# Forming the queries through W^T W and splitting the retention weights inside the attention loop

## The chip, the cores and the metric

One core of one Trainium2 chip runs the whole layer in one launch. The metric is device microseconds of that core; of a kernel's runs the median is shown. Engines that matter here: TensorE (matmuls and transposes), VectorE, ScalarE, GpSimd, and SyncE, whose queue issues the loads.

## The reference, cut to what matters

The layer is a cross-attention, a retention layer and a mixture of eight experts, each with a residual. The change lies in the cross-attention; the retention only receives its five weights from there.

```python
def xattn(ix, iother, W, b):                  # ix: layernorm(x), 2 x 512 x 512; iother: ctx, 2 x 8192 x 512
    ex = einsum('bld,ed->ble', ix, W) + b
    eother = einsum('bld,ed->ble', iother, W) + b
    scores = einsum('bld,bmd->blm', ex, eother)
    return einsum('blm,bmd->bld', softmax(scores), iother)
# x = x + xattn(layernorm(x), ctx); then retention with Wq, Wk, Wv, Wg, Wo; then the experts
```

The kernel never forms eother. A score is ex . (W c + b) = (W^T ex) . c + ex . b, so it forms "queries" q = W^T ex, multiplies them with the raw context, and adds the number ex . b of each row (the tile `ex_b`).

## The kernel before, in words

All products keep near-fp32 precision by splitting each operand into a high and a low f16 half; `three` (L70) issues the three matmuls hi.hi, hi.lo, lo.hi. A 512 x 512 matrix is four blocks of 128 partitions (KD = 4); 512 columns are one matmul. ScalarE makes the high half (a conversion), VectorE the low half (a subtraction), so each split is ScalarE, then VectorE, then TensorE.

There is no scheduler: each engine's program is written out by hand in order, and semaphores are waited for in place. An engine that waits holds everything behind it in its own order.

The front, up to the attention loop, goes as follows. SyncE loads x of batch 0 in four pieces (`x_in0` to `x_in3`), the identity, W transposed (`wxt`), x of batch 1 in one piece (`x_in4`), W (`wxn`), the bias, and two context chunks, each as `ctx_t` (transposed) and `ctx_n`. VectorE normalises x (`norm_stats` L127, `norm_scale`, `norm_apply` L151), TensorE transposes it (`norm_turn` L160) into one of the banks `LN_BANKS`, ScalarE and VectorE make `xt_hi` (L166) and `xt_lo` (L171). For each batch TensorE then makes ex (48 matmuls, L612), ScalarE adds the bias (L387) and splits off the high half (L392), VectorE the low half (L479); TensorE makes q (48 matmuls, L625), ScalarE and VectorE split it (L399, L487); and 48 matmuls of one column give ex . b (L633). Between the two batches ScalarE and VectorE split the first context chunk (`t_high` L354, `t_low` L450, `n_high` L362, `n_low` L456).

GpSimd meanwhile clears the accumulator (L326, tile XN) and splits the five retention weights, each 128 x 2048: scale (L336), cast (L338), subtract (L340). Weights 0 and 1 are loaded by SyncE into the two buffers `raw_w` once W^T and W have left them (L310); 2 to 4 by GpSimd itself (L344). Weights 3 and 4 overwrite the halves of W^T and W, so GpSimd waits for the last matmul of the front (L330).

The attention loop runs over 128 units, a unit being 128 queries against 512 context rows: per context chunk 4 units (LT), 8 per pair of chunks, 8 pairs per batch. It is a software pipeline of slots (j = -2 to 7 for pair 0, which is written out, then a hardware loop). In slot j TensorE makes the scores of unit j+2, transposes the probabilities of unit j+1 (L660), and multiplies those of unit j with the context (12 + 4 + 12 instructions). VectorE in its slot: accumulate the unit before (L558, L563), one piece each of `t_low` and `n_low` for the next chunk, the maximum of the scores and three small steps (L575 to L583), the low half of the transposed probabilities (L589). ScalarE: a piece each of `t_high` and `n_high`, the high half of the transposed probabilities (L418), two exponentials (L426, L429). TensorE's scores wait for the maximum chain two slots later through `prob`; SyncE loads chunk n+2 when the four halves of chunk n are done (L311 to L315).

Of the kernel before, what the change touches and what calls it, by code (L numbers as in the profile page):

```python
# [15 lines left out]
F16 = mybir.dt.float16  # L16
# [180 lines left out]
def cross_attention(nc, t, s, arena):  # L197
# [17 lines left out]
    ext_hi = again.take([KD, SEQ], F16)  # L215
    ext_lo = again.take([KD, SEQ], F16)
    arena.at = max(arena.at, again.at)
    ext = arena.take([2, SEQ])
# [3 lines left out]
    xb_lo = arena.take([KD], F16)  # L222
    ex_b = arena.take([TILES])
# [9 lines left out]
    LN_BANKS = (tp[0], tp[1], tp[6], tp[7])  # L233
# [42 lines left out]
    with ExitStack() as ctx:  # L276
        names = NORM_SEMS + [
            "x_in0", "x_in1", "x_in2", "x_in3", "x_in4", "wxt_in", "wxn_in", "xb_in",
            "ident_in", "raw_in0", "raw_in1", "raw_late0", "raw_late1",
            "wx_hi", "wx_lo", "xb_s", "xb_h", "xb_l", "ex_psum", "ex", "ex_hi", "ex_lo",  # L280
            "q_psum", "q_hi", "q_lo", "exb_psum", "exb", "init", "acc_init", "w_s", "w_h", "w_l",
# [7 lines left out]
        def _(sp):  # L289
            for n in batch_tiles(0):  # L290
                sp.dma_start(X[:, n, :], t["x"][:, n, :]).then_inc(sem[f"x_in{n}"], 16)
            sp.dma_start(s["ident"][:, :], t["ident"]).then_inc(sem["ident_in"], 16)
            sp.dma_start(raw_w[:, 0, :, :], t["wxt"]).then_inc(sem["wxt_in"], 16)
            sp.dma_start(X[:, LT:TILES, :], t["x"][:, LT:TILES, :]).then_inc(sem[f"x_in{LT}"], 16)
            sp.dma_start(raw_w[:, 1, :, :], t["wxn"]).then_inc(sem["wxn_in"], 16)
# [7 lines left out]
            def chunk(i, parity):  # L303
                sp.dma_start(ctx_t[:, parity, :, :], rows("ctx_t", i)).then_inc(sem[f"ct_in{parity}"], 16)
                sp.dma_start(ctx_n[:, parity, :, :], rows("ctx_n", i)).then_inc(sem[f"cn_in{parity}"], 16)
            chunk(0, 0)
            chunk(1, 1)
            for n in range(2):
                sp.wait_ge(sem["wx_lo"], KD * (n + 1))
                sp.dma_start(raw_w[:, n, :, :], t["w5"][n]).then_inc(sem[f"raw_in{n}"], 16)  # L310
            with sp.Fori(1, PAIRS) as i:  # L311
                for parity in range(2):
                    for part in ("ct_hi", "ct_lo", "cn_hi", "cn_lo"):
                        sp.wait_ge(sem[part], (2 * i + parity - 1) * KD)
                    chunk(2 * i + parity, parity)  # L315
# [6 lines left out]
        @block.gpsimd  # L322
        def _(pool):
            pool.memset(zeros, 0.0).then_inc(sem["zero"], 1)
            pool.wait_ge(sem["xt_psum"], TILES)
            pool.memset(acc[:, :, :], 0.0).then_inc(sem["acc_init"], 1)  # L326

            for n in range(N_W):
                if n == 3:
                    pool.wait_ge(sem["exb_psum"], BATCH)  # L330
                raw = raw_w[:, n % 2, :, :]
                if n < 2:
                    pool.wait_ge(sem[f"raw_in{n}"], 16)
                else:
                    pool.wait_ge(sem[f"raw_late{n % 2}"], 16 * (n // 2))
                pool.tensor_scalar(raw, raw, W_SCALE, None, ALU.mult).then_inc(sem["w_s"], 1)  # L336
                pool.wait_ge(sem["w_s"], n + 1)
                pool.tensor_copy(s["w_hi"][:, n, :, :], raw).then_inc(sem["w_h"], 1)  # L338
                pool.wait_ge(sem["w_h"], n + 1)
                pool.tensor_tensor(s["w_lo"][:, n, :, :], raw, s["w_hi"][:, n, :, :], ALU.subtract)\  # L340
                    .then_inc(sem["w_l"], 1)
                if n + 2 < N_W:
                    pool.wait_ge(sem["w_l"], n + 1)
                    pool.dma_start(raw, t["w5"][n + 2]).then_inc(sem[f"raw_late{n % 2}"], 16)  # L344

        @block.scalar
        def _(act):
# [17 lines left out]
            def w_high(n, name):  # L365
                act.wait_ge(sem[name], 16)
                for k in range(KD):
                    act.activation(s["w_hi"][:, 3 + n, k, :], raw_w[:, n, k, :], ACT.Copy, scale=W_SCALE)\
                       .then_inc(sem["wx_hi"], 1)
            norm_root(act, s, sem, batch_tiles(0), 0)  # L370
            for i in (0, 1):
                norm_high(act, s, LN_BANKS, sem, i, i)
            w_high(0, "wxt_in")
            for i in (2, 3):
                norm_high(act, s, LN_BANKS, sem, i, i)
            norm_root(act, s, sem, batch_tiles(1), 1)
            w_high(1, "wxn_in")
# [4 lines left out]
            for b in range(BATCH):  # L382
                for e in range(KD):
                    n = b * KD + e
                    act.wait_ge(sem["ex_psum"], n + 1)
                    wait(act, sem["ex_lo"], n - 1)
                    act.activation(ext[:, n % 2, :], bank[2 + n % 2][:, :], ACT.Identity,  # L387
                                   bias=xb[:, e:e + 1], scale=1 / W_SCALE).then_inc(sem["ex"], 1)
                    act.wait_ge(sem["ex"], n + 1)
                    if b and e == 0:  # L390
                        act.wait_ge(sem["exb_psum"], b)
                    act.activation(ext_hi[:, e, :], ext[:, n % 2, :], ACT.Copy).then_inc(sem["ex_hi"], 1)  # L392
                if b == 0:
                    for i in batch_tiles(1):
                        norm_high(act, s, LN_BANKS, sem, i, i)
                for d in range(KD):
                    n = b * KD + d
                    act.wait_ge(sem["q_psum"], n + 1)
                    act.activation(qt_hi[:, d, b * SEQ:(b + 1) * SEQ], bank[4 + n % 2][:, :], ACT.Copy,  # L399
                                   scale=1 / W_SCALE).then_inc(sem["q_hi"], 1)  # L400
                if b == 0:
                    for k in range(KD):
                        t_high(0, k, k, 0)
                    for k in range(KD):
                        n_high(0, k, k, 0)
            act.wait_ge(sem["init"], 2)

            def slot(i, j):
                if within(i, j + 2 + LT):
                    t_high(*split_piece(i, j + 2))  # L410
# [28 lines left out]
        def _(dve):  # L439
            def w_low(n):  # L440
                for k in range(KD):
                    dve.wait_ge(sem["wx_hi"], n * KD + k + 1)
                    dve.scalar_tensor_tensor(out=s["w_lo"][:, 3 + n, k, :], in0=raw_w[:, n, k, :],
                                             scalar=W_SCALE, in1=s["w_hi"][:, 3 + n, k, :],
                                             op0=ALU.mult, op1=ALU.subtract).then_inc(sem["wx_lo"], 1)
# [12 lines left out]

            for i in batch_tiles(0):
                dve.wait_ge(sem[f"x_in{i}"], 16)  # L460
                norm_stats(dve, s, sem, i)
            norm_vector(dve, s, LN_BANKS, sem, batch_tiles(0))
            w_low(0)
# [1493 lines left out]
```

## Time and profile before

| | us |
|---|---|
| median of 3 runs | 1407.72 |
| lowest, highest run | 1406.29, 1408.1 |
| span of the profiled execution | 1406.3 |
| first matmul of 512 columns | 16.22 |
| first score matmul | 87.19 |
| transposes of the attention loop's last unit but one | 804.92 |

The profiled execution's span, 1406.3, is that of the lowest run to a tenth, so nothing to speak of lies around it. Rows of an engine's timeline give start, duration, engine, line, operation, what is written from what, shapes and count, and in brackets idle time ahead of it and what ended that. A matmul's duration includes its way through the array; successive ones overlap, so their cost is the distance of their starts.

### The profile page before, as it was taken

The numbers are of one execution on the slowest core, as the hardware profiler recorded it, in microseconds if no ns is written. First come the engines' busy times: TensorE is split into PE (matmuls) and PEld (weight loads), VectorE is DVE, ScalarE is ACT, GpSimd is POOL, SyncE is SP. The second block draws the span as 40 slices with busy tenths as digits, with TensorE's granted clock in tenths as the row PEclk, the third lists the DMA queues.
The fourth block names the chain that finished last, engine by engine and source line by source line (L and its number), as shares of the span: only waits on it lengthen the run. The fifth ranks groups of instructions, "written<-read, shape, count | busy, mean of one in ns | idle before, by whom it ended". The sixth has DMA issues, their size and how long they took to land. (4 is left out here: it accounts for less than half of the span.)

```text
span 1406.3 us, 23749 instructions
## 1 busy us (share of the span) xinstructions
PE 1305.3 (93%) x8012; PEld 720.5 (51%) x8012; DVE 1000.1 (71%) x1969; ACT 669.2 (48%) x1397; POOL 194.3 (14%) x129
## 2 busy tenths in 40 slices
PE   6579999999999999999999978887859999999998
PEld 3234554455445544544454534443346776676674
DVE  6858666677666767666766777888888666575666
ACT  4324444444444444444444432344346766666672
POOL 1951000000000000000000015533054000000013
PEclk9889999999999999999999988998879999999999
DMA  7211312223131322213134040000057665566654
GB/s 301 105 45 60 121 62 117 92 87 119 60 119 60 119 80 99 116 63 119 60 119 179 1 162 1 1 2 1 1 210 270 261 221 202 220 246 246 246 195 135
DMA packets 35502, 173.12 MB, mean 123 GB/s; under 512 B 5975, under 2 KB 6487, under 8 KB 18048
## 3 DMA queue, kind: packets, MB, share of 16 engines
q1 hardware_dynamic: 32464, 162.21, 30.6%
q0 software_dynamic: 2992, 10.30, 2.1%
q8 instruction: 29, 0.48, 0.1%
q14 instruction: 17, 0.14, 0.0%
HBM read 159.58 MB, written 14.16 MB: 124 GB/s over the span
## 5 line engine op out<-in xcount | busy, mean ns | idle before, releaser
L72 PE MATMUL bank<-arena_sb 128*128 128x512 f16 (+3 forms) x1872 | 637.7, 343 | 5.6 <-DVE arena_sb L1005 2.4
L74 PE MATMUL bank<-arena_sb 128*128 128x512 f16 (+3 forms) x1872 | 637.6, 342 | 0.0
L73 PE MATMUL bank<-arena_sb 128*128 128x512 f16 (+3 forms) x1872 | 637.6, 342 | 0.0
L74 PEld LDWEIGHTS bank<-arena_sb 128*128 128x128 f16 (+1 forms) x1872 | 182.8, 98 | 156.8
L72 PEld LDWEIGHTS bank<-arena_sb 128*128 128x128 f16 (+1 forms) x1872 | 182.6, 98 | 152.6 <-issue 8.3
L73 PEld LDWEIGHTS bank<-arena_sb 128*128 128x128 f16 (+1 forms) x1872 | 182.7, 98 | 142.9
L418 ACT ACTIVATE arena_sb<-bank 128x512 f16<-128x512 f32 x128 | 76.4, 597 | 318.7 <-PE bank L660 318.7
L558 DVE SCALAR_TENSOR_TENSOR XN_sb<-XN_sb,arena_sb,bank 128x512 f32 (+1 forms) x128 | 95.5, 746 | 126.8 <-PE bank L74 126.8
L1695 DVE SCALAR_TENSOR_TENSOR arena_sb<-arena_sb 128x512 f16<-128x512 f32 x256 | 158.0, 686 | 14.2 <-ACT arena_sb L1554 7.5
L787 POOL TENSOR_TENSOR arena_sb<-arena_sb 128x256 f32<-128x256 f32 x32 | 34.5, 1108 | 731.3 <-DMA arena_sb<-q_sin 716.8
L575 DVE TENSOR_REDUCE arena_sb<-bank 128x1 f32<-128x512 f32 x128 | 88.4, 691 | 48.8 <-PE bank L74 48.7
L450 DVE TENSOR_TENSOR arena_sb<-arena_sb 128x512 f16<-128x512 f32 x128 | 99.7, 780 | 2.7 <-ACT arena_sb L354 2.3
L456 DVE TENSOR_TENSOR arena_sb<-arena_sb 128x512 f16<-128x512 f32 x128 | 96.8, 758 | 0.0
L589 DVE SCALAR_TENSOR_TENSOR arena_sb<-bank,arena_sb 128x512 f16<-128x512 f32 x128 | 87.7, 685 | 1.1 <-ACT arena_sb L418 1.1
L429 ACT ACTIVATE arena_sb<-bank,arena_sb 128x512 f32<-128x512 f32 x128 | 86.3, 674 | 0.1
L1732 DVE TENSOR_TENSOR arena_sb<-arena_sb 128x1024 f16<-128x1024 f32 x32 | 39.2, 1225 | 63.6 <-ACT arena_sb L1589 62.8
L1562 ACT ACTIVATE arena_sb<-arena_sb 128x512 f16<-128x512 f32 x128 | 70.0, 618 | 26.8 <-PE bank L74 26.6
L660 PE MATMUL bank<-ident_sb,arena_sb 128*128 128x128 f32 x512 | 77.0, 273 | 5.9 <-ACT arena_sb L429 5.9
L1579 ACT ACTIVATE arena_sb<-bank,arena_sb 128x256 f32<-128x256 f32 x128 | 53.4, 472 | 60.7 <-PE bank L74 60.7
L362 ACT ACTIVATE arena_sb<-arena_sb 128x512 f16<-128x512 f32 x128 | 79.1, 620 | 3.1 <-PE bank L74 0.7
L660 PEld LDWEIGHTS bank<-ident_sb,arena_sb 128*128 128x128 f32 x512 | 63.7, 141 | 31.6 <-ACT arena_sb L429 7.8
L354 ACT ACTIVATE arena_sb<-arena_sb 128x512 f16<-128x512 f32 x128 | 78.7, 617 | 0.0
(197 smaller groups left out, 1337.8 us busy)
## 6 DMA issues: line engine op xcount, KB each, us to landing
arena_sb<-fc SPq DMA_DIRECT2D x64, 1024.0 KB, 4.9
arena_sb<-ctx_t SPq DMA_DIRECT2D x32, 1024.0 KB, 4.8
arena_sb<-ctx_n SPq DMA_DIRECT2D x32, 1024.0 KB, 6.8
disp<-arena_sb SPq DMA_DIRECT2D x16, 256.0 KB, 8.8
arena_sb<-disp SPq DMA_DIRECT2D x7, 512.0 KB, 5.7
expert_out<-arena_sb SPq DMA_DIRECT2D x7, 512.0 KB, 3.3
arena_sb<-w POOLq DMA_DIRECT2D x3, 1024.0 KB, 5.2
arena_sb<-w SPq DMA_DIRECT2D x2, 1024.0 KB, 8.5
```

What stands on the lines that cost most here:

```text
L72: pe.matmul(out, left_hi, right_hi, start=first, stop=False)
L73: pe.matmul(out, left_hi, right_lo, start=False, stop=False)
L74: return pe.matmul(out, left_lo, right_hi, start=False, stop=last)
L362: act.activation(n_hi[:, parity * KD + k, :], ctx_n[:, parity, k, :], ACT.Copy)\
L429: act.activation(prob[:, m, :], bank[m][:, :], ACT.Exp, bias=nbias[:, q:q + 1], accum_out=rows[:, q:q + 1]).then_inc(sem["prob"], 1)
L450: dve.tensor_tensor(t_lo[:, parity * KD + k, :], ctx_t[:, parity, k, :], t_hi[:, parity * KD + k, :], ALU.subtract).then_inc(sem["ct_lo"], 1)
L456: dve.tensor_tensor(n_lo[:, parity * KD + k, :], ctx_n[:, parity, k, :], n_hi[:, parity * KD + k, :], ALU.subtract).then_inc(sem["cn_lo"], 1)
L558: dve.scalar_tensor_tensor(out=sums, in0=sums, scalar=alpha[:, q:q + 1], in1=bank[4 + m][:, :], op0=ALU.mult, op1=ALU.add)\
L575: dve.reduce_max(cmax[:, q:q + 1], bank[m][:, :], AX).then_inc(sem["cmax"], 1)
L589: dve.scalar_tensor_tensor(out=pt_lo[:, 4 * m:4 * m + 4, :], in0=tp[2 + m][:, :, :], scalar=P_SCALE, in1=pt_hi[:, 4 * m:4 * m + 4, :], op0 ...
L660: last = pe.transpose(tp[2 + m][:, k, :], prob[:, m, k * P:(k + 1) * P], s["ident"][:, :])
L1695: dve.scalar_tensor_tensor(out=lo[:, par * KD + k, :], in0=raw[:, par, k, :], scalar=W_SCALE, in1=hi[:, par * KD + k, :], op0=ALU.mult, op ...
```

## The change

M = W^T W is formed once (48 matmuls), with u = W^T b (48 matmuls of one column) and |b|^2 (one matmul with a matrix of ones); then q = M xn + u with 48 matmuls per batch, and ex . b = xn . u + |b|^2. `wxt` and ex go away; W is loaded first, in four pieces, ahead of x; x of batch 1 is loaded after the first chunk. M uses banks 2 to 5, the small products bank 6, and `LN_BANKS` has three banks. The transposes of batch 1's x and their splits are threaded between the query groups. GpSimd's weight split is dropped: SyncE loads all five weights, and ScalarE (`w_high`) and VectorE (`w_low`) split two quarters of a weight in each of the ten slots of pair 0. TensorE's wait for all low halves of the queries moves from slot 0 to slot 4 (j == LT).

```diff
-    LN_BANKS = (tp[0], tp[1], tp[6], tp[7])
+    LN_BANKS = (tp[0], tp[1], tp[7])
+    SMALL = bank[6]
...
         def _(sp):
+            for k in range(KD):
+                sp.dma_start(raw_w[:, 0, k, :], t["wxn"][:, k, :]).then_inc(sem[f"wx_in{k}"], 16)
             for n in batch_tiles(0):
                 sp.dma_start(X[:, n, :], t["x"][:, n, :]).then_inc(sem[f"x_in{n}"], 16)
             sp.dma_start(s["ident"][:, :], t["ident"]).then_inc(sem["ident_in"], 16)
-            sp.dma_start(raw_w[:, 0, :, :], t["wxt"]).then_inc(sem["wxt_in"], 16)
-            sp.dma_start(X[:, LT:TILES, :], t["x"][:, LT:TILES, :]).then_inc(sem[f"x_in{LT}"], 16)
-            sp.dma_start(raw_w[:, 1, :, :], t["wxn"]).then_inc(sem["wxn_in"], 16)
...
+            def weight(n):
+                if n == 1:
+                    sp.wait_ge(sem["wx_lo"], KD)
+                elif n:
+                    sp.wait_ge(sem["w_hi"], KD * (n - 1))
+                    sp.wait_ge(sem["w_lo"], KD * (n - 1))
+                sp.dma_start(raw_w[:, 1 - n % 2, :, :], t["w5"][n]).then_inc(sem[f"raw_in{n % 2}"], 16)
             chunk(0, 0)
+            sp.dma_start(X[:, LT:TILES, :], t["x"][:, LT:TILES, :]).then_inc(sem[f"x_in{LT}"], 16)
             chunk(1, 1)
-            for n in range(2):
-                sp.wait_ge(sem["wx_lo"], KD * (n + 1))
-                sp.dma_start(raw_w[:, n, :, :], t["w5"][n]).then_inc(sem[f"raw_in{n}"], 16)
-            with sp.Fori(1, PAIRS) as i:
+            weight(0)
+            weight(1)
+            next_chunk(1, 0)
+            weight(2)
+            weight(3)
+            next_chunk(1, 1)
+            weight(4)
+            with sp.Fori(2, PAIRS) as i:
...
         def _(pool):
+            pool.memset(all_ones, 1.0).then_inc(sem["ones"], 1)
             pool.memset(zeros, 0.0).then_inc(sem["zero"], 1)
             pool.wait_ge(sem["xt_psum"], TILES)
             pool.memset(acc[:, :, :], 0.0).then_inc(sem["acc_init"], 1)
-            for n in range(N_W):
...
         def _(act):
+            for k in range(KD):
+                act.wait_ge(sem[f"wx_in{k}"], 16)
+                act.activation(s["w_hi"][:, 4, k, :], raw_w[:, 0, k, :], ACT.Copy, scale=W_SCALE)\
+                   .then_inc(sem["wx_hi"], 1)
             norm_root(act, s, sem, batch_tiles(0), 0)
...
+            for i in batch_tiles(0):
+                norm_high(act, s, LN_BANKS, sem, i, i)
+            for k in range(KD):
+                t_high(0, k, k, 0)
+            norm_root(act, s, sem, batch_tiles(1), 1)
+            for k in range(KD):
+                act.wait_ge(sem["m_psum"], k + 1)
+                act.activation(s["w_hi"][:, 3, k, :], bank[2 + k][:, :], ACT.Copy, scale=1 / W_SCALE)\
+                   .then_inc(sem["m_hi"], 1)
...
+            query_high(0)
+            for i in (LT + 2, LT + 3):
+                norm_high(act, s, LN_BANKS, sem, i, i)
+            for k in range(KD):
+                n_high(0, k, k, 0)
+            query_high(1)
             def slot(i, j):
+                if isinstance(i, int) and i == 0:
+                    w_high((j + 2) // 2, j % 2 * 2)
+                    w_high((j + 2) // 2, j % 2 * 2 + 1)
...
         def _(dve):
+            for i in batch_tiles(0):
+                norm_low(dve, s, LN_BANKS, sem, i, i)
+            for k in range(KD):
+                t_low(0, k, k, 0)
             dve.wait_ge(sem[f"x_in{LT}"], 16)
             for i in batch_tiles(1):
                 norm_stats(dve, s, sem, i)
             norm_scale(dve, s, sem, batch_tiles(1), LT, 1)
+            for k in range(KD):
+                dve.wait_ge(sem["m_hi"], k + 1)
+                dve.scalar_tensor_tensor(out=s["w_lo"][:, 3, k, :], in0=bank[2 + k][:, :],
+                                         scalar=1 / W_SCALE, in1=s["w_hi"][:, 3, k, :],
+                                         op0=ALU.mult, op1=ALU.subtract).then_inc(sem["m_lo"], 1)
...
+            query_low(0)
+            norm_low(dve, s, LN_BANKS, sem, LT + 3, LT + 3)
+            for k in range(KD):
+                n_low(0, k, k, 0)
+            query_low(1)
...
+                if isinstance(i, int) and i == 0:
+                    w_low((j + 2) // 2, j % 2 * 2)
+                    w_low((j + 2) // 2, j % 2 * 2 + 1)
                 if within(i, j + 2 + LT):
                     t_low(*split_piece(i, j + 2))
...
         def _(pe):
+            for e in range(KD):
+                if e == 2:
+                    pe.wait_ge(sem["ident_in"], 16)
+                    for i in batch_tiles(0):
+                        norm_turn(pe, s, LN_BANKS, sem, i, i)
+                pe.wait_ge(sem["wx_lo"], e + 1)
+                for d in range(KD):
+                    last = three(pe, bank[2 + d][:, :], s["w_hi"][:, 4, e, d * P:(d + 1) * P],
+                                 s["w_lo"][:, 4, e, d * P:(d + 1) * P], s["w_hi"][:, 4, e, :],
+                                 s["w_lo"][:, 4, e, :], e == 0, e == KD - 1)
...
             for b in range(BATCH):
+                seq = slice(b * SEQ, (b + 1) * SEQ)
                 pe.wait_ge(sem["xt_lo"], SEQ_TILES * (b + 1))
                 for d in range(KD):
                     n = b * KD + d
+                    wait(pe, sem["q"], n - 3)
                     for e in range(KD):
+                        if n == 0:
+                            pe.wait_ge(sem["m_lo"], max(e + 1, d + 1))
+                        last = three(pe, bank[2 + d][:, :], s["w_hi"][:, 3, e, d * P:(d + 1) * P],
+                                     s["w_lo"][:, 3, e, d * P:(d + 1) * P], xt_hi[:, e, seq],
+                                     xt_lo[:, e, seq], e == 0, e == KD - 1)
                     last.then_inc(sem["q_psum"], 1)
+                    if b == 0 and d:
+                        norm_turn(pe, s, LN_BANKS, sem, LT + d - 1, LT + d - 1)
...
+                if b == 0:
+                    norm_turn(pe, s, LN_BANKS, sem, LT + 3, LT + 3)
...
-                    if isinstance(i, int) and i == 0 and j == 0:
+                    if isinstance(i, int) and i == 0 and j == LT:
                         pe.wait_ge(sem["q_lo"], BATCH * KD)
```

## Rows read from the trace of the kernel before

**Rows 1.** The page, section 1: busy time of the engines, share of the span, instructions.
```profile
PE 1305.3 (93%) x8012; PEld 720.5 (51%) x8012; DVE 1000.1 (71%) x1969; ACT 669.2 (48%) x1397; POOL 194.3 (14%) x129
```
**Rows 2.** Stretches: from and to, length, busy time (instructions) of each engine, clock, DMA.
```profile
core 0: us, PE busy (x) PEld busy (x) DVE busy (x) ACT busy (x) POOL busy (x), PEclk, DMA share, GB/s
16.22:20.01 3.79, 3.79 (x10) 1.32 (x11) 3.79 (x7) 0.00 (x0) 0.00 (x0) 1.00 1.00 419
20.37:23.18 2.81, 2.81 (x14) 1.27 (x13) 2.47 (x10) 2.38 (x6) 0.00 (x0) 1.00 1.01 423
53.70:73.00 19.30, 0.02 (x1) 0.01 (x1) 18.35 (x7) 2.52 (x4) 18.44 (x7) 0.61 0.44 163
73.03:78.10 5.07, 5.07 (x13) 1.72 (x13) 0.00 (x0) 0.00 (x0) 0.24 (x1) 0.50 0.59 207
87.19:119.66 32.47, 25.99 (x130) 12.09 (x127) 29.46 (x42) 12.48 (x30) 22.92 (x6) 1.00 0.00 1
119.66:142.13 22.47, 22.47 (x113) 11.28 (x112) 15.56 (x37) 10.13 (x24) 0.00 (x0) 1.00 0.24 94
```
**Rows 3.** Timelines of VectorE and GpSimd while TensorE is idle.
```profile
43.50 9.31 DVE L450 TENSOR_TENSOR arena_sb<-arena_sb 128x512 f16<-128x512 f32 x4
52.74 12.04 DVE L456 TENSOR_TENSOR arena_sb<-arena_sb 128x512 f16<-128x512 f32 x4
66.86 6.07 DVE L479 TENSOR_TENSOR arena_sb<-arena_sb 128x512 f16<-128x512 f32 x2 [0.87 <-ACT arena_sb L392]
...
55.25 4.37 POOL L340 TENSOR_TENSOR w_lo_sb<-arena_sb,w_hi_sb 128x2048 f16<-128x2048 f32 x1
```
**Rows 4.** Line 450 from 130 us on: count, shortest/median/longest in ns, first and last start.
```profile
L450 DVE TENSOR_TENSOR arena_sb<-arena_sb x116: 683/684/687, 129.3 to 775.2; 128x512 f16<-128x512 f32 x116
```
**Rows 5.** TensorE's timeline: transposes, one-column matmuls, the first scores, the loop's transposes.
```profile
29.21 1.91 PE L160 MATMUL bank<-ident_sb,XN_sb 128*128 128x128 f32 x16
...
85.99 0.17 PE L72 MATMUL bank<-arena_sb 128*128 128x1 f16 x1
...
87.19 0.38 PE L72 MATMUL bank<-arena_sb 128*128 128x512 f16 x1
...
100.25 0.66 PE L660 MATMUL bank<-ident_sb,arena_sb 128*128 128x128 f32 x4 [3.27 <-ACT arena_sb L429]
100.75 0.38 PE L72 MATMUL bank<-arena_sb 128*128 128x512 f16 x1
...
119.69 0.60 PE L660 MATMUL bank<-ident_sb,arena_sb 128*128 128x128 f32 x4
...
804.92 0.60 PE L660 MATMUL bank<-ident_sb,arena_sb 128*128 128x128 f32 x4
```
**Rows 6.** Load of W^T: its issue on SyncE's queue, and the time to landing.
```profile
3.09 0.43 SPq L293 DMA_DIRECT2D arena_sb<-wxt  x1
...
arena_sb<-wxt SPq DMA_DIRECT2D x1, 1024.0 KB, 7.4
```
**Rows 7.** Timelines of the start: statistics, first transposes, conversions, subtractions.
```profile
3.66 0.69 DVE L127 BATCH_NORM_STATS2 stats_sb<-X_sb 128x6 f32<-128x512 f32 x1 [3.66 <-DMA X_sb<-x]
6.66 0.69 DVE L127 BATCH_NORM_STATS2 stats_sb<-X_sb 128x6 f32<-128x512 f32 x1 [0.62 <-DMA X_sb<-x]
9.01 2.79 PE L160 MATMUL bank<-ident_sb,XN_sb 128*128 128x128 f32 x12 [9.01 <-DVE XN_sb L151]
11.49 2.18 ACT L368 ACTIVATE w_hi_sb<-arena_sb 128x512 f16<-128x512 f32 x4
15.39 2.49 DVE L443 SCALAR_TENSOR_TENSOR w_lo_sb<-arena_sb,w_hi_sb 128x512 f16<-128x512 f32 x4
17.80 2.46 DVE L127 BATCH_NORM_STATS2 stats_sb<-X_sb 128x6 f32<-128x512 f32 x4
```
**Rows 8.** VectorE's timeline: the same step of two units, while it catches up.
```profile
112.83 0.16 DVE L580 TENSOR_TENSOR arena_sb<-arena_sb 128x1 f32<-128x1 f32 x1
...
116.75 0.16 DVE L580 TENSOR_TENSOR arena_sb<-arena_sb 128x1 f32<-128x1 f32 x1
```

More of the change, by code:

```diff
@@ L214, in cross_attention @@
     again.at = at_pt
[L215 to L216 removed]
+    q32 = again.take([4, SEQ])
     arena.at = max(arena.at, again.at)
[L218 removed]
     xb = arena.take([KD])
@@ L222, in cross_attention @@
     xb_lo = arena.take([KD], F16)
+    u = arena.take([KD])
+    u_cols = arena.take([KD])
+    u_hi = arena.take([KD], F16)
+    u_lo = arena.take([KD], F16)
+    xb_sq = arena.take([KD])
+    xb_sum = arena.take([4])
+    norm_b = arena.take([4])
+    all_ones = arena.take([P])
     ex_b = arena.take([TILES])
@@ L277, in cross_attention @@
         names = NORM_SEMS + [
[L278 to L281, printed above, removed]
+            "x_in0", "x_in1", "x_in2", "x_in3", "x_in4", "wx_in0", "wx_in1", "wx_in2", "wx_in3", "xb_in",
+            "ident_in", "raw_in0", "raw_in1", "ones",
+            "wx_hi", "wx_lo", "xb_s", "xb_h", "xb_l", "xb_sq", "xb_sum", "m_psum", "m_hi", "m_lo",
+            "u_psum", "u", "u_cols", "u_hi", "u_lo", "norm_b",
+            "q_psum", "q", "q_hi", "q_lo", "exb_psum", "exb", "init", "acc_init", "w_hi", "w_lo",
             "ct_in0", "ct_in1", "cn_in0", "cn_in1", "ct_hi", "ct_lo", "cn_hi", "cn_lo",
@@ L439, in _, with w_low @@
         def _(dve):
[L440 to L445, printed above, removed]
+            def w_low(n, k):
+                dve.wait_ge(sem["w_hi"], n * KD + k + 1)
+                dve.scalar_tensor_tensor(out=s["w_lo"][:, n, k, :], in0=raw_w[:, 1 - n % 2, k, :],
+                                         scalar=W_SCALE, in1=s["w_hi"][:, n, k, :],
+                                         op0=ALU.mult, op1=ALU.subtract).then_inc(sem["w_lo"], 1)
             def t_low(parity, k, count, pair):
@@ L498, in _ @@
+            query_low(0)
+            norm_low(dve, s, LN_BANKS, sem, LT + 3, LT + 3)
+            for k in range(KD):
+                n_low(0, k, k, 0)
+            query_low(1)
             dve.wait_ge(sem["init"], 2)
@@ new lines, in _ @@
+            pe.wait_ge(sem["ones"], 1)
+            pe.wait_ge(sem["xb_sum"], 1)
+            pe.matmul(SMALL[:, 32:33], all_ones, xb_sum[:, 0:1], start=True, stop=True)
+            pe.wait_ge(sem["xb_l"], 1)
+            for d in range(KD):
+                for e in range(KD):
+                    last = three(pe, SMALL[:, 16 + d:17 + d], s["w_hi"][:, 4, e, d * P:(d + 1) * P],
+                                 s["w_lo"][:, 4, e, d * P:(d + 1) * P], xb_hi[:, e:e + 1],
+                                 xb_lo[:, e:e + 1], e == 0, e == KD - 1)
```

188 lines of the change are left out of this document (76 added, 112 removed).

## The prediction

> **What bounds the kernel now.** I read the page's busy line first, then stretches of the first 142 us, then the engines' timelines inside the stretch that looked wrong, then single lines. TensorE is busy 93% of the span, GpSimd 14% [rows 1]. From 119.69 us to the last units of the attention loop TensorE is the bound: its transposes (L660) come every (804.92 - 119.69) / 122 = 5.617 us [rows 5], and in 119.66 to 142.13 it has no idle time while VectorE is busy 15.56 of 22.47 us [rows 2]. The change touches nothing behind pair 0 of that loop, so what counts is how early the loop reaches this pace; every us gained there is a us of the span.
>
> Ahead of it, TensorE is idle from 53.7 to 73.0 us, and the granted clock in this stretch is 0.61; then 12 matmuls take 5.07 us at 0.50 before full speed returns [rows 2]. What it waits for is VectorE: four 128x512 subtractions with both inputs in SBUF take 9.31 us, four more 12.04, two more 6.07, while GpSimd works through 128x2048 pieces of the retention weights, one of them 4.37 us long [rows 3]. The same line takes 0.684 us in all its 116 later executions, when GpSimd rests [rows 4]. So GpSimd's reading of SBUF holds VectorE up, and VectorE holds TensorE up. It goes on in the first units of the loop: from 87.19 to 119.66 TensorE is busy 25.99 of 32.47 us [rows 2].
>
> **What the front costs now, as a sum to the first score matmul at 87.19 [rows 5].** Start at 16.22; 192 matmuls of 512 columns at 0.216 (14 starts in 2.81 us, 13 gaps) = 41.5; two cold starts, 3.79 - 9 x 0.216 = 1.85 and 5.07 - 12 x 0.216 = 2.5; 19.3 idle [rows 2]; 16 transposes 1.9; 96 one-column matmuls at 0.025 (48 from 85.99 to 87.19) = 2.4 [rows 5]. That is 85.7; the other 1.5 are short waits.
>
> **The change, step by step.** *M = W^T W.* W's first quarter is now the first load, and takes the place and size of x's first piece, which had landed at 3.66 [rows 7]. One conversion on ScalarE (a fourth of 2.18), one subtraction on VectorE (a fourth of 2.49) and about 0.2 of waits [rows 7]: TensorE starts near 5.0. It does 24 matmuls, 5.2, with a cold start of 1.85: 12.0. Here it turns to the transposes of x. The second megabyte of the queue was wxt, issued at 3.09 and landed 7.4 later, at 10.5 [rows 6]; x now stands in its place. From the last piece of x to the first transpose it took 9.01 - 6.66 = 2.35 [rows 7], so 12.9. With three banks instead of four the fourth tile's transpose waits for the first tile's low half: VectorE ends the four scalings at about 14.2, has some 0.5 of small work, and subtracts for 0.62, so that transpose ends near 15.9. TensorE stands still or only transposes from 12.0 to 15.9. The other 24 matmuls bring it to 21.1, the 48 one-column ones for u (1.2) to 22.3.
>
> *Wait on M's low half.* TensorE's queries stand behind m_lo, and m_lo in VectorE's queue behind three norm_low (1.9), four t_low (2.5), four statistics (2.46 [rows 7]) and the scale (about 1.0, what is left of the 2.35 after a statistic and a scaling): 15.3 + 7.9 = 23.2; the first of four m_hi and m_lo then makes 24.1. So TensorE waits 1.8 more. The load of batch 1's x, moved behind two chunk loads on SP's queue, is the fifth megabyte; at 419 GB/s [rows 2] a megabyte takes 2.5, so it lands near 10.5 + 3 x 2.5 = 18, ahead of its use at 19.7. If a megabyte took the 3.8 that wxt took behind x, it would be 22, and m_lo some 2 later.
>
> *Queries.* 48 matmuls (10.4), the three sets of transposes threaded in (1.4) and 48 one-column ones (1.2): 37.1. The last set and its two halves on ScalarE and VectorE are not covered, 0.5 + 1.4: 39.0. Batch 1: 10.4 + 1.2: the first score starts at 50.6. Per batch 48 matmuls instead of 96, and 48 for M: 48 fewer in all, 10.4. Gain to this point 87.2 - 50.6 = 36.6. The second wait on the queries' low half moves past slot 0 and costs nothing: those halves are done by about 51.5, and the slot that asks is over 20 us later.
>
> *Weights in the loop.* GpSimd's work goes, and with it its hold on VectorE: of the 32.47 us of the loop's start 6.5 are idle now [rows 2], and these go. In exchange each of the ten slots of pair 0 gets two conversions on ScalarE (2 x 0.55) and two subtractions on VectorE (2 x 0.62 = 1.24). While it caught up, VectorE made a slot in 116.75 - 112.83 = 3.92 us [rows 8]; with 1.24 it is 5.16, under TensorE's 5.617, so from the second unit on TensorE hides them, with 0.46 to spare per slot. While the pipeline fills nothing hides the two pieces ahead of the second unit's maximum; I count 0.9 of TensorE idle there. The bounds are 0 and 10 x 1.24 = 12.4, all pieces on the path; a gain is excluded, since these two engines only get more work. I take the value near the lower end because the row of the free slot is nearest. SP issues the weights between the chunk loads: two before the loop, then each when its buffer is free, two whole slots before its use, 11.2 us against a landing of 7.4 [rows 6]. Net 6.5 - 0.9 = 5.6.
>
> *GpSimd's remaining memset* of the accumulator now falls at about 38 to 41 us beside four n_low. If it held them up by all of their 2.5, nothing waits: TensorE's next wait on VectorE is twelve us later.
>
> Sum: 36.6 + 5.6 = 42.2. The profiled execution's span is 1406.3, that of the fastest run shown, 1.4 under the median. From the span the new one is 1364.1, from the median 1365.5, which I forecast.
>
> **Clock.** TensorE waited 3.27 us before 100.25 and the next matmul, at 100.75, took the 0.38 of full speed [rows 5]; before 73.0 it waited 19.3 and came back at 0.50 [rows 2]. My gaps (3.9, 1.8, 1.4) lie by the first row, so I count no second cold start. The Trainium skill, "TensorE: Matmul & The Clock Gate", section "Part 4: PE-mode transpose", says that transposes do not count as matmuls do for the clock; by that the gap from 12.0 to 15.9 would be one of no activity and M's second half would start at half clock. The 16 transposes before 16.22 and the half-speed matmuls after them agree, though nothing ran at full speed before them.
>
> **The rivals.** (1) *Cold again.* M's second half at 1.2 GHz costs 1.85, but it ends at 22.9 and u at 24.1, just where m_lo lets the queries start: hidden. Then the queries of one or both batches start cold too: +1.85 or +3.7, 1367.4 to 1369.2. For it: half speed after 73.0. Against it: full speed after 3.27 idle.
> (2) *Pair 0 bound by the vector engines.* w_low waits for w_high, which stands behind the exponential of the slot before. If this ring does not overlap, a slot takes 5.16 + 1.1 = 6.26, 0.64 over 5.617: ten slots, 6.4, 1371.9. Against it: ScalarE is busy 10.13 of 22.47 us in the steady loop [rows 2].
> (3) *GpSimd is not what holds VectorE up*, but ScalarE or the loads. Then the 19.3, the 2.5 and the 5.6 stay: 1365.5 + 27.4 = 1392.9. [rows 4] speaks against it.
> (4) *Slower: the weights' loads exposed.* If SP's waits in the loop let a weight start only when its slot already stands, each costs load and split in series, 7.4 + 2.2 + 2.5 = 12.1, five times 60.5: 1365.5 + 60.5 = 1426. It decides from 42.2 / 5 = 8.4 per weight. For it: weights 2 to 4 wait for both halves of the one before, behind a chunk's four waits. Against it: the 11 us of lead.
>
> **How the numbers follow.** Forecast 0.63 (alone 1361 to 1369, the gaps of 3.9, 1.8 and 1.4 partly closed or x landing later); rival 1 0.15; rival 2 0.12; rival 3 0.04; rival 4 0.03; 0.03 for a front without the three gaps, 7.1 less, near 1358. The range 1359 to 1374 takes the forecast and the first two rivals. 0.2% is 2.8 us, what a measurement of this kernel can tell from no change: faster 0.96, same 0.01, slower 0.03.
>
> **What would show it.** No TensorE idle time over 5 us ahead of the loop; t_low and n_low at 0.68 in the front; the first 512-column matmul near 5, the first score near 51, and L660's fifth unit near 77; GpSimd under 10 us busy in the cross-attention; 144 matmuls of 512 columns before the scores; no idle time of TensorE in slots 2 to 7. Wrong would be: a long wait of TensorE on m_lo or on w_lo's neighbours in VectorE's queue, half-clock matmuls after 20 us, or ScalarE waiting for a raw weight.

## The result, and the profile after

The changed kernel takes 1368.21 us (median of four runs, 1363.88 to 1369.03) against 1407.01 for the kernel before (four runs, 1398.48 to 1408.1): a ratio of 0.972, with 0.9686 to 0.9753 as its 95% interval. That is 38.8 us, where 42.2 were forecast, and 2.7 above the forecast of 1365.5. Its profiled execution took 1369.03 for a span of 1366.9, so about 2 us lie around a span. The same holds for the kernel before, where a later run of 1408.13 has a span of 1406.3; that its profiled span equals its lowest run to a tenth was therefore chance. From span to span the gain is 39.4.

The page of the changed kernel, first line and section 1:

```profile
span 1366.9 us, 23772 instructions
PE 1292.6 (95%) x8014; PEld 716.3 (52%) x8014; DVE 974.8 (71%) x1987; ACT 675.6 (49%) x1411; POOL 135.7 (10%) x112
```

TensorE's share rose from 93 to 95%, GpSimd has lost three tenths of its busy time [rows 1]. Where the time went is read at marks that both traces have. First TensorE's timeline of the changed kernel (start, length, instructions, and in brackets the idle time before it and what ended it): the start of M, the transposes of x, the first queries of each batch, the first score, three units of the loop, and the last transposes at the end of the attention.

```profile
5.52 0.61 PE L72 MATMUL bank<-w_hi_sb 128*128 128x512 f16 x1 [5.52 <-DVE w_lo_sb L476]
...
14.24 1.50 PE L160 MATMUL bank<-ident_sb,XN_sb 128*128 128x128 f32 x12 [1.29 <-DVE XN_sb L151]
...
16.57 0.63 PE L160 MATMUL bank<-ident_sb,XN_sb 128*128 128x128 f32 x4 [0.83 <-DVE xt_lo_sb L171]
...
25.43 0.38 PE L72 MATMUL bank<-xt_hi_sb,w_hi_sb 128*128 128x512 f16 x1 [1.73 <-DVE w_lo_sb L502]
...
40.35 0.52 PE L72 MATMUL bank<-xt_hi_sb,w_hi_sb 128*128 128x512 f16 x1 [1.42 <-DVE xt_lo_sb L171]
...
53.61 0.38 PE L72 MATMUL bank<-arena_sb 128*128 128x512 f16 x1
...
63.56 0.66 PE L716 MATMUL bank<-ident_sb,arena_sb 128*128 128x128 f32 x4 [1.27 <-ACT arena_sb L444]
...
80.47 0.60 PE L716 MATMUL bank<-ident_sb,arena_sb 128*128 128x128 f32 x4
86.08 0.60 PE L716 MATMUL bank<-ident_sb,arena_sb 128*128 128x128 f32 x4
...
775.22 1.04 PE L160 MATMUL bank<-ident_sb,XN_sb 128*128 128x128 f32 x8
```

And the last of these marks in the kernel before:

```profile
814.44 1.04 PE L160 MATMUL bank<-ident_sb,XN_sb 128*128 128x128 f32 x8
```

The first score comes 87.19 - 53.61 = 33.6 us earlier [rows 5]; the fifth unit of the loop, at 80.47, 39.2 earlier than the 119.69 of before; the last transposes, at 775.22, again 39.2 earlier. So the whole gain is made before the loop reaches its pace, and the pace itself, 86.08 - 80.47 = 5.61, did not change. No wait of TensorE in the front is longer than 1.73 us once M has begun; the 19.3 us of idle time [rows 2] are gone.

The stretches of the changed kernel (from and to, length, busy time and instructions of each engine, granted clock, DMA share, GB/s):

```profile
5.50:9.30 3.80, 3.78 (x9) 1.34 (x10) 1.48 (x3) 1.58 (x4) 0.00 (x0) 1.00 0.94 247
12.80:17.04 4.24, 2.12 (x18) 1.78 (x18) 3.86 (x15) 2.08 (x6) 0.00 (x0) 1.00 1.01 427
17.04:22.20 5.16, 5.16 (x26) 2.44 (x24) 4.91 (x9) 2.67 (x5) 0.00 (x0) 1.00 1.02 429
22.20:25.43 3.23, 1.50 (x52) 1.42 (x51) 2.62 (x10) 1.56 (x5) 0.00 (x0) 1.00 1.00 419
36.60:40.35 3.75, 2.33 (x59) 2.03 (x56) 2.11 (x5) 3.19 (x6) 1.36 (x1) 1.00 0.02 7
40.35:43.99 3.64, 3.64 (x10) 1.32 (x11) 2.34 (x4) 1.29 (x3) 2.16 (x1) 0.53 0.15 18
53.61:80.47 26.86, 25.49 (x131) 12.34 (x127) 23.40 (x52) 18.86 (x43) 0.00 (x0) 1.00 0.23 79
80.47:102.94 22.47, 22.47 (x114) 11.28 (x113) 20.59 (x46) 14.67 (x33) 0.00 (x0) 1.00 0.35 141
```

Three things are to be seen. The steady loop has no idle time of TensorE (22.47 of 22.47) although VectorE is now busy 20.59 us there instead of 15.56 [rows 2]: the split weights fit. M's second half runs 24 matmuls in 5.16 us, which is full speed. (M's first nine matmuls, in 3.80 us from 5.50 on, are the cold start that the forecast counted; the clock column reads 1.00 there although they run at half that pace.) And from 40.35 to 43.99 the granted clock is 0.53: the first matmuls of batch 1's queries run at the lower level, 1.2 GHz, which nothing in the forecast paid for.

### The profile page after: what moved, and what is told of

It reads as the page before. It is cut to its first block and busy times, and to the rows that moved or that the text cites. A ratio compares the mean times of both kernels' runs of the same rounds, so it can differ in the third digit from the quotient of the medians.

```text
span 1366.9 us, 23772 instructions
## 1 busy us (share of the span) xinstructions
PE 1292.6 (95%) x8014; PEld 716.3 (52%) x8014; DVE 974.8 (71%) x1987; ACT 675.6 (49%) x1411; POOL 135.7 (10%) x112
## 5 line engine op out<-in xcount | busy, mean ns | idle before, releaser
L72 PE MATMUL bank<-arena_sb 128*128 128x512 f16 (+2 forms) x1840 | 634.6, 345 | 5.1 <-DVE arena_sb L1061 2.5
L74 PE MATMUL bank<-arena_sb 128*128 128x512 f16 (+2 forms) x1840 | 634.5, 345 | 0.0
L73 PE MATMUL bank<-arena_sb 128*128 128x512 f16 (+2 forms) x1840 | 634.5, 345 | 0.0
L74 PEld LDWEIGHTS bank<-arena_sb 128*128 128x128 f16 (+1 forms) x1840 | 180.2, 98 | 156.8
L72 PEld LDWEIGHTS bank<-arena_sb 128*128 128x128 f16 (+1 forms) x1840 | 180.0, 98 | 151.5 <-issue 8.4
L73 PEld LDWEIGHTS bank<-arena_sb 128*128 128x128 f16 (+1 forms) x1840 | 180.1, 98 | 142.8
L465 DVE TENSOR_TENSOR arena_sb<-arena_sb 128x512 f16<-128x512 f32 x128 | 87.5, 685 | 0.0
L471 DVE TENSOR_TENSOR arena_sb<-arena_sb 128x512 f16<-128x512 f32 x128 | 87.4, 685 | 0.0
L1788 DVE TENSOR_TENSOR arena_sb<-arena_sb 128x1024 f16<-128x1024 f32 x32 | 39.2, 1226 | 62.4 <-ACT arena_sb L1645 61.6
```

Of the source, the lines that this page charges most:

```text
L72: pe.matmul(out, left_hi, right_hi, start=first, stop=False)
L73: pe.matmul(out, left_hi, right_lo, start=False, stop=False)
L74: return pe.matmul(out, left_lo, right_hi, start=False, stop=last)
L465: dve.tensor_tensor(t_lo[:, parity * KD + k, :], ctx_t[:, parity, k, :], t_hi[:, parity * KD + k, :], ALU.subtract).then_inc(sem["ct_lo"], 1)
L471: dve.tensor_tensor(n_lo[:, parity * KD + k, :], ctx_n[:, parity, k, :], n_hi[:, parity * KD + k, :], ALU.subtract).then_inc(sem["cn_lo"], 1)
```

## Experiments

The total scatters by several us for reasons that lie far behind the change (last section). So for each kernel two readings are given: the median with the ratio, and its *mark*, the start of the last transposes of the attention in its trace (814.44 before, 775.22 after). Edits worth one to three us are read at the mark.

### Which half of the change made how much

**Weights only.** The kernel before, with the split of the retention weights moved from GpSimd to ScalarE and VectorE in pair 0; the front otherwise as before.

```diff
 # before.py, GpSimd
-            for n in range(N_W):
-                ...
 # ScalarE, and likewise w_low on VectorE
             def slot(i, j):
+                if isinstance(i, int) and i == 0:
+                    wl_high((j + 2) // 2, j % 2 * 2)
+                    wl_high((j + 2) // 2, j % 2 * 2 + 1)
```

> The kernel before with only the weight split moved from GpSimd into the ten slots of pair 0 (ScalarE and VectorE); ex, q and the order of the front as before. Theory, GpSimd's reading of SBUF holds VectorE: the 19.3 us of TensorE idle, the 2.5 of half clock after them and about 5 us of the loop's start go, t_low and n_low take 0.68 in the front; 27 less, about 1380 (1377 to 1383). Rival, ScalarE or the loads hold VectorE: no change, 1407, or slower by the split, up to 1419.

Measured: 1384.1 us, ratio 0.9835 [0.9812, 0.9858], 23.9 faster than before; mark 789.43, 25.0 earlier. Three us short of the expectation, and a little outside its bounds. Its trace, at batch 1's queries:

```profile
56.68 0.38 PE L72 MATMUL bank<-arena_sb,w_hi_sb 128*128 128x512 f16 x1 [2.21 <-issue]
```

This 2.21 is TensorE's longest wait once its 512-column matmuls have begun; the 19.3 us are gone with nothing but GpSimd's work taken away. The shortfall can be read in the trace: these 2.21, where none was counted, and a front that began 0.75 later in this execution (first 512-column matmul at 16.97 for 16.22).

**M only.** The changed kernel, with the split of the weights put back on GpSimd.

```diff
 # after.py, GpSimd
+            for n in range(N_W):
+                ...
 # ScalarE and VectorE
-                if isinstance(i, int) and i == 0:
-                    w_high((j + 2) // 2, j % 2 * 2)
-                    w_high((j + 2) // 2, j % 2 * 2 + 1)
```

> The changed kernel with the weight split put back on GpSimd, its order and loads as before. Theory: GpSimd starts after the last transposes at about 39 us and reads for five weights of 11.5 us plus two loads, to about 105; VectorE's subtractions with two SBUF inputs are held there, and the first units of the loop lose at least the 6.5 us of TensorE idle that they lost before, more since more of GpSimd's work now lies beside the loop: 1375 to 1385. Rival, GpSimd isn't the cause: within 1 us of the changed kernel, 1368.

Measured: 1390.85 us, ratio 0.9883 [0.9859, 0.9907], 22.6 slower than the changed kernel; mark 798.11. The front is the changed one (queries at 24.86), and GpSimd's work, now begun at 43.69, lies beside the loop's start. GpSimd's and TensorE's timelines there:

```profile
43.69 5.38 POOL L351 TENSOR_SCALAR arena_sb<-arena_sb 128x2048 f32<-128x2048 f32 x1
...
101.82 4.38 POOL L355 TENSOR_TENSOR w_lo_sb<-arena_sb,w_hi_sb 128x2048 f16<-128x2048 f32 x1
```

```profile
62.98 0.76 PE L720 MATMUL bank<-ident_sb,arena_sb 128*128 128x128 f32 x4 [4.61 <-ACT arena_sb L451]
...
88.17 1.11 PE L720 MATMUL bank<-ident_sb,arena_sb 128*128 128x128 f32 x4 [3.82 <-ACT arena_sb L451]
```

The changed kernel makes the transposes of these two units, the first and the fourth, without a wait, and waits only 1.27 us ahead of the second. Here seven waits from 62.98 to 107.24 make 17.5 us, and behind three of them (4.61, 3.82 and 2.61) TensorE comes back at the lower clock. That is why the run lies 6 us above the expected 1375 to 1385, where at least 6.5 us of waits were counted and no clock. At the mark the two halves gained 25.0 and 814.44 - 798.11 = 16.3, together 41.3, against 39.2 for both: additive within 2.1, so neither hides much of the other's gain.

**GpSimd only writes.** The kernel before, with GpSimd's scale, cast and subtraction replaced by seven memsets per weight (the retention weights are then zeros), so that it is as long at work but reads nothing.

```diff
-                pool.tensor_scalar(raw, raw, W_SCALE, None, ALU.mult).then_inc(sem["w_s"], 1)
+                for k in range(2):
+                    pool.memset(raw, 0.0).then_inc(sem["w_p"], 1)
+                    pool.wait_ge(sem["w_p"], 4 * n + k + 1)
+                pool.memset(raw, 0.0).then_inc(sem["w_s"], 1)
...
```

> The kernel before, GpSimd's scale, cast and subtract of each weight replaced by seven memsets of the same tiles (it only writes; the retention weights are then zeros). Theory, it is GpSimd's reading that holds VectorE: t_low and n_low take 0.68, no long TensorE idle, about 1379 (1376 to 1382). Rival, any GpSimd work in SBUF holds VectorE: the stall stays in proportion to GpSimd's busy time, 1395 to 1410.

Measured: 1381.59 us, ratio 0.9819 [0.9796, 0.9841]; mark 786.82, 27.6 earlier than before. GpSimd's timeline and VectorE's, in the same stretch:

```profile
41.43 3.67 POOL L344 MEMSET w_lo_sb<- 128x2048 f16 x2
45.16 1.80 POOL L346 MEMSET w_lo_sb<- 128x2048 f16 x1
```

```profile
42.85 2.48 DVE L455 TENSOR_TENSOR arena_sb<-arena_sb 128x512 f16<-128x512 f32 x4
45.25 2.49 DVE L461 TENSOR_TENSOR arena_sb<-arena_sb 128x512 f16<-128x512 f32 x4
```

The same four subtractions that took 9.31 and 12.04 us beside a reading GpSimd [rows 3] take 2.48 and 2.49 beside a writing one. So it is GpSimd's reading, not its being at work, that held VectorE up, and this is worth the whole of rival 3's price, about 27 us. The Trainium skill, "SBUF — State Buffer", section "Who interferes with whom", has this rule: a VectorE instruction with two SBUF inputs contends with a GpSimd instruction that reads SBUF, not with one that only writes it. These rows agree.

**No split.** The changed kernel without the weights' split and without their loads (the retention weights are zeros).

```diff
-                if isinstance(i, int) and i == 0:
-                    w_high((j + 2) // 2, j % 2 * 2)
-                    w_high((j + 2) // 2, j % 2 * 2 + 1)
...
+            pool.memset(s["w_hi"][:, :, :, :], 0.0)
+            pool.memset(s["w_lo"][:, :, :, :], 0.0)
```

> The changed kernel without the split in pair 0 and without the loads of the five weights (they are zeros). Theory: only what stands ahead of the second unit's maximum was exposed, 0.9 less, about 1367.3 (1366.3 to 1368.3). Rival, ScalarE and VectorE bind pair 0: 6 less, about 1362.

Measured: 1367.42 us, ratio 0.9714 [0.969, 0.9738]; mark 773.68, 1.5 earlier than the changed kernel. Its fifth unit:

```profile
78.93 0.60 PE L706 MATMUL bank<-ident_sb,arena_sb 128*128 128x128 f32 x4
```

80.47 - 78.93 = 1.5: that is all that five weights cost in the loop, split and loads together, where 0.9 was counted. In the changed kernel's trace no engine waits there for the load of a raw weight.

### The half clock in batch 1's queries

What TensorE did before 40.35 was: the last queries of batch 0, 48 one-column matmuls, the last transposes of x, and 1.42 us of waiting for the last two halves. One edit takes the wait away, one shortens the wait ahead of batch 0's queries, one joins the two, and one fills the wait. All four are edits of the changed kernel, which ran again beside three of them.

**Changed kernel again.**

> The changed kernel once more, unaltered, beside the next three. 1368.2 (1366 to 1370). Its trace shows whether the half-clock start of batch 1's queries at 40.35 us comes again: if it hangs on the 3.7 us without a 512-column matmul that end there, it does; if it is chance, it may be gone, with 1.7 less.

Measured: 1368.07 us, ratio 0.9732 [0.9714, 0.9749]; mark 776.40. This time the first queries of both batches ran at the lower level (stretches, columns as above):

```profile
25.12:28.05 2.93, 2.93 (x7) 0.99 (x8) 2.79 (x9) 0.80 (x3) 0.00 (x0) 0.50 0.65 260
41.53:45.10 3.57, 3.57 (x10) 1.24 (x11) 2.35 (x4) 1.29 (x3) 2.16 (x1) 0.54 0.15 18
```

So the same gap may or may not cost the clock: before 25.12 TensorE had waited 1.73 us, as it had in the first trace before 25.43. "M only", whose front is the same, shows the third case, batch 0 slow and batch 1 not, behind the same wait of 1.42:

```profile
26.00:29.42 3.42, 3.42 (x10) 1.25 (x9) 2.69 (x9) 0.40 (x2) 0.00 (x0) 0.52 0.42 172
41.46:45.14 3.68, 3.68 (x17) 1.68 (x18) 2.35 (x4) 2.14 (x5) 3.61 (x2) 1.00 0.02 7
```

**Turns early.** Batch 1's transposes and halves one group of queries earlier, so that the last piece is covered.

```diff
-                    if b == 0 and d:
-                        norm_turn(pe, s, LN_BANKS, sem, LT + d - 1, LT + d - 1)
+                    if b == 0:
+                        for i in ((LT,), (LT + 1, LT + 2), (LT + 3,), ())[d]:
+                            norm_turn(pe, s, LN_BANKS, sem, i, i)
...
```

> The changed kernel with batch 1's transposes one query group earlier (after the first, second, second and third group), so that their halves are done before the one-column matmuls end. Theory: TensorE's wait of 1.42 us ahead of batch 1's queries goes, and with it the 1.7 us of half clock: 3.1 less, 1365.1 (1364 to 1366). Rival, the half clock doesn't hang on this gap: 1.4 less, 1366.8. Rival, other waits take its place (banks, ScalarE's order): no change.

Measured: 1365.93 us, ratio 0.9709 [0.969, 0.9729]; first score at 50.26, mark 771.87, 3.4 earlier than after: the 1.42 and the 1.7 both went, and no matmul there ran at the lower level.

**Chunk later.** The split of the first context chunk moved from ahead of M's halves to between the two batches' queries, so that VectorE reaches m_lo earlier.

```diff
 # VectorE; t_high on ScalarE likewise
-            for k in range(KD):
-                t_low(0, k, k, 0)
             dve.wait_ge(sem[f"x_in{LT}"], 16)
...
             for k in range(KD):
                 n_low(0, k, k, 0)
+            for k in range(KD):
+                t_low(0, k, k, 0)
             query_low(1)
```

> The changed kernel with the split of the first chunk's transposed half (four steps on ScalarE, four on VectorE) moved from ahead of M's low half to between the two batches' queries. Theory: the wait on M's low half (1.73 us) was VectorE's queue, so it goes: 1.7 less, 1366.5 (1365.5 to 1367). Rival, ScalarE or the load of batch 1's x sets M's low half: no change; rival, the moved steps delay batch 1's halves: slower by up to 2.

Measured: 1364.44 us, ratio 0.9706 [0.9687, 0.9726]; first score at 52.76, mark 774.37. The wait fell as expected:

```profile
24.58 0.38 PE L72 MATMUL bank<-xt_hi_sb,w_hi_sb 128*128 128x512 f16 x1 [0.48 <-DVE w_lo_sb L500]
```

0.48 instead of 1.73, but the queries start only 0.85 earlier, because x's first transposes came 0.4 later in this execution (14.64). Half of the expected 1.7 was found at the mark, and the half clock stood. The median, a little under the expected range, says nothing here: the mark moved by only 0.85.

**Both.** The two edits together, measured twice.

> Both edits at once. Theory: the gains add, 4.8 less, 1363.4 (1362 to 1365). Rival, they hide one another: no better than the better one.

> The kernel of the run before with both edits, once more, beside the next three: 1362 to 1363.5; the last transposes of the attention part at 770.7 us.

Measured: 1362.01 us, ratio 0.9682 [0.9664, 0.97], mark 770.71; again 1365.54, ratio 0.9698 [0.968, 0.9716], mark 770.88. The marks of the one kernel differ by 0.17, the medians by 3.5. At the mark both edits are worth 4.3 to 4.5, the sum of the two.

**Filler.** The changed kernel with six unused 512-column matmuls in the 1.42 us; nothing is ready earlier.

```diff
+                if b:
+                    pe.wait_ge(sem["xt_lo"], LT + 2)
+                    for n in range(6):
+                        pe.matmul(bank[7][:, :], s["w_hi"][:, 3, 0, 0:P], xt_hi[:, 0, 0:SEQ], start=True, stop=True)
                 pe.wait_ge(sem["xt_lo"], SEQ_TILES * (b + 1))
```

> The changed kernel with six 512-column matmuls, whose result nobody uses, in TensorE's wait of 1.42 us ahead of batch 1's queries. Theory A, the standing still of these 1.42 us brings the half clock: the queries start at full speed, 1.7 less at the first score (53.6 becomes 51.9). Theory B, the 2.3 us of transposes and one-column matmuls ahead of it have brought it already: half clock as before, no gain, and the six matmuls take 2.6 instead of 1.3, so 1.2 more.

Measured: 1366.71 us, ratio 0.9697 [0.9668, 0.9725]; mark 773.90. TensorE's timeline, and the stretch after the filler:

```profile
39.13 1.46 PE L668 MATMUL bank<-xt_hi_sb,w_hi_sb 128*128 128x512 f16 x6
40.71 0.39 PE L72 MATMUL bank<-xt_hi_sb,w_hi_sb 128*128 128x512 f16 x1
...
52.29 0.38 PE L72 MATMUL bank<-arena_sb 128*128 128x512 f16 x1
```

```profile
42.00:46.50 4.50, 4.50 (x22) 2.06 (x21) 1.75 (x3) 1.72 (x4) 0.88 (x1) 1.00 0.47 157
```

The queries run at full speed. From batch 0's first query (25.79 here) to the first score (52.29) it is 26.50 us instead of 53.61 - 25.43 = 28.18: 1.68 us back from work that is thrown away. So the 1.7 is the clock's and no wait for data. That the gap is its cause rests on this one trace and on the five in which the gap is closed (and the transposes ahead of it moved), since with the gap there is one trace in five without the half clock.

### A better version

**W in halves.** Both edits above, and the third and fourth quarter of W loaded behind x, since M needs them only after x's transposes.

```diff
-            for k in range(KD):
+            for k in (0, 1):
                 sp.dma_start(raw_w[:, 0, k, :], t["wxn"][:, k, :]).then_inc(sem[f"wx_in{k}"], 16)
             for n in batch_tiles(0):
                 sp.dma_start(X[:, n, :], t["x"][:, n, :]).then_inc(sem[f"x_in{n}"], 16)
             sp.dma_start(s["ident"][:, :], t["ident"]).then_inc(sem["ident_in"], 16)
+            for k in (2, 3):
+                sp.dma_start(raw_w[:, 0, k, :], t["wxn"][:, k, :]).then_inc(sem[f"wx_in{k}"], 16)
...
```

> Both edits, and W's third and fourth quarter loaded behind x instead of ahead of it. Theory: x landed late behind them, so the first transposes come 1.0 to 1.5 earlier and M's second half with them; if nothing else binds, 1.2 less than with the two edits alone. Rival, VectorE's queue to M's low half binds: no gain; rival, the quarters now land after TensorE asks for them: up to 1 more.

Measured: 1360.03 us, ratio 0.9655 [0.9629, 0.9681]; first score 47.94, mark 769.55. Its transposes of x and its first query:

```profile
13.32 1.47 PE L160 MATMUL bank<-ident_sb,XN_sb 128*128 128x128 f32 x12
...
22.94 0.38 PE L72 MATMUL bank<-xt_hi_sb,w_hi_sb 128*128 128x512 f16 x1 [0.34 <-DVE w_lo_sb L509]
```

The transposes come 0.9 earlier than in the changed kernel and the queries 2.5, and the wait on m_lo is 0.34. This version beats both kernels: 5.7 us earlier at the mark than the changed one.

**First weight early.** The same, with the first retention weight split between the queries of batch 1, while ScalarE and VectorE have time.

```diff
                     n = b * KD + d
+                    if b:
+                        w_high(0, d)
                     act.wait_ge(sem["q_psum"], n + 1)
...
-                if isinstance(i, int) and i == 0:
+                if isinstance(i, int) and i == 0 and j >= 0:
                     w_high((j + 2) // 2, j % 2 * 2)
```

> As the run before, and the first retention weight split between batch 1's query groups, where ScalarE and VectorE rest 1.2 and 1.9 us per group, instead of in slots -2 and -1. Theory: the exposed 1.4 us of the pipeline's filling go, 1.4 less than the run before. Rival, the pieces delay the queries' halves: no gain.

Measured: 1362.94 us, ratio 0.9664 [0.9638, 0.969]; mark 768.05. The mark is 1.5 earlier than that of W in halves, the cost that "no split" had found; the median is not lower, since the intervals overlap and the scatter behind the mark is larger than the edit.

## Why the prediction was right or wrong

**Right: what bounds.** That GpSimd's reading holds VectorE up, and VectorE TensorE, is shown by "weights only" (the reading moved) and "GpSimd only writes" (the reading removed, the work kept). In the changed kernel four t_low and, beside the memset, four n_low take what they take alone:

```profile
18.48 2.49 DVE L465 TENSOR_TENSOR arena_sb<-arena_sb 128x512 f16<-128x512 f32 x4
...
40.21 2.48 DVE L471 TENSOR_TENSOR arena_sb<-arena_sb 128x512 f16<-128x512 f32 x4
```

The bound of 2.5 for the memset was thus not needed.

**Right: the loop.** Net 5.6 was forecast between first score and fifth unit; it is (119.69 - 87.19) - 26.86 = 5.6. That it fits so well is luck. Without the split the same stretch takes 78.93 - 53.70 = 25.2 us and has no idle time:

```profile
53.70:78.93 25.23, 25.23 (x130) 12.37 (x127) 17.93 (x42) 13.46 (x31) 17.20 (x2) 1.00 0.00 1
```

So GpSimd's hold had cost 32.47 - 25.23 = 7.2 there, not the 6.5 of idle time, and the split costs 26.86 - 25.23 = 1.6, not 0.9: two misses of 0.7 that cancel. In pair 0, while VectorE catches up, its same step of two slots lies 72.62 - 67.50 = 5.12 apart, forecast 5.16:

```profile
67.50 0.16 DVE L621 TENSOR_TENSOR arena_sb<-arena_sb 128x1 f32<-128x1 f32 x1
...
72.62 0.16 DVE L621 TENSOR_TENSOR arena_sb<-arena_sb 128x1 f32<-128x1 f32 x1
```

Rival 2, which needed more than 5.617, is out by this. Rival 4 is out as no engine waits for a raw weight, and rival 3 by the two experiments.

**Right: the waits.** On m_lo 1.73 (forecast 1.8), on the last halves 1.42 (1.4).

**Wrong: "so I count no second cold start".** This is the step that failed. Nine query starts from 40.35 to 43.99 take 3.64 instead of 9 x 0.216 = 1.94: 1.7 us. Half-clock matmuls after 20 us were one of the prediction's own signs of being wrong. The step judged gaps by their idle time alone, from one row (3.27 idle, then full speed), and that row does not hold even for gaps of its own kind. In "M only" the loop's transposes, behind the loop's 512-column matmuls as in that row, waited 2.61, and what followed ran at 0.51:

```profile
107.24 0.66 PE L720 MATMUL bank<-ident_sb,arena_sb 128*128 128x128 f32 x4 [2.61 <-ACT arena_sb L451]
107.73 0.59 PE L72 MATMUL bank<-arena_sb 128*128 128x512 f16 x1
```

```profile
107.69:111.10 3.41, 3.41 (x11) 1.20 (x10) 3.00 (x7) 1.88 (x7) 0.00 (x0) 0.51 0.43 178
```

Behind a wait of 2.46 in the same trace, at 77.79, it was full speed again. Ahead of 40.35 stood 48 one-column matmuls and four transposes, and the 1.42 came on top. Of the five traces with this gap four show the half clock behind it (the changed kernel twice, "no split", "chunk later"; not "M only"); the six with the gap closed or filled show none ("turns early", "both" twice, "filler", "W in halves", "first weight early").

Rival 1 said that the queries of one or both batches start cold, at 1.85 each, and that is what the four traces with the changed front as it is show: batch 1, both, batch 0, batch 1. But it was to come with a cold second half of M. There the rule cited in the prediction from the Trainium skill, "TensorE: Matmul & The Clock Gate", section "Part 4: PE-mode transpose", would have made M's second half cold, and the trace does not agree: but for the end of one matmul, 12.80 to 17.04 holds only transposes and waits, yet 17.04 to 22.20 ran at full speed.

What tells the gaps that cost the clock from those that do not is open. It is not their length (1.42 did, 2.46 and 3.27 did not), and one-column matmuls are not needed for it (none stood ahead of 107.24). The wait of 1.73 ahead of batch 0's queries gave full speed in the changed kernel, "no split", "turns early" and "filler", and half speed in two other traces. No run took the one-column matmuls away alone, or the wait before batch 0 alone with batch 1's closed.

**Mis-sized: x's landing.** The transposes of x were put at 12.9 and came at 14.24; everything from there to 40.35 is 1.1 to 1.35 late, and nothing else is added on the way (15.9 became 17.04, 21.1 became 22.20, 24.1 became 25.43, 39.0 became 40.35). The prediction took x's landing, 10.5, from the second megabyte of the kernel before. Here the last piece of x was issued at 4.0 and landed 7.8 us later, at 11.86, and VectorE's statistics followed it:

```profile
2.61 3.21 SPq L301 DMA_DIRECT2D X_sb<-x  x4
...
X_sb<-x SPq DMA_DIRECT2D x4, 256.0 KB, 7.6
...
9.95 2.62 DVE L127 BATCH_NORM_STATS2 stats_sb<-X_sb 128x6 f32<-128x512 f32 x4
```

From there to the first transpose it took 14.24 - 11.86 = 2.38, forecast 2.35. From 5.50 to 9.30 the queue moved only 247 GB/s, where the kernel before had moved 328 in the same stretch, and 419 to 429 from 12.80 on; why it was slower is open. That M itself began 0.5 late costs nothing, since TensorE stands idle for 1.29 before these transposes. "W in halves", which puts only half of W ahead of x, has them at 13.32, right behind M's first half and without a wait, which bears this out.

**The sum.** 1.35 late and 1.7 of clock make the 3.0 by which the first score missed (53.61 for 50.6); with the net 5.6 of the loop's start, right by two misses that cancel, the gain at the marks is 42.2 - 3.0 = 39.2. The time fell inside the range of 1359 to 1374, and its part left out of the forecast is one that rival 1 named.

## What to carry to other kernels

In this kernel, elementwise work on GpSimd that reads SBUF was paid for on VectorE's queue, in whatever small subtractions stood there; spread over ScalarE and VectorE, in slots where they have time, the same work cost 1.5 us instead of some 27. When work is threaded into matmuls, the last piece has to be covered too: an uncovered 1.4 us behind one-column matmuls and transposes cost 1.4 of waiting and, in four traces of five, 1.7 of clock. A single row in which a gap cost no clock is no warrant for the next gap: here 3.27 us were free once in the kernel before, and 2.61 and 1.42 in other traces were not. And edits of one or two us are read at a mark in the trace behind the edit, not in the total.

## What the runs showed that was not expected

The retention stage, whose code no edit touches, is what makes the totals scatter. From the mark to the first large matmuls of the experts it takes, in the changed kernel and in "turns early" (stretches, columns as above):

```profile
775.22:999.20 223.98, 170.44 (x1630) 88.62 (x1629) 182.17 (x348) 82.51 (x142) 84.73 (x71) 0.86 0.13 46
```

```profile
771.87:989.40 217.53, 162.69 (x1630) 86.90 (x1629) 181.71 (x348) 82.28 (x142) 84.80 (x71) 0.89 0.13 48
```

The same 1630 matmul instructions take 170.44 us of TensorE in the one and 162.69 in the other, at a mean granted clock of 0.86 and 0.89; over the traces of the kernel before and of those with the changed front this stage lasts 217.5 to 226.4 us. VectorE's busy time differs by 0.46 us between these two. So it is TensorE's clock that varies there, between bursts of matmuls, and by more than any of the small edits is worth. Why one execution gets a better clock than another in this stage was not tried.
